# A graph layer on eight cores: x and the third unit of adj in smaller pieces, and the products with adj_lo behind those with adj_hi

## The chip, the cores and the metric

The kernel runs on all 8 cores of one Trainium2 chip, with no communication between them. The metric is the device time of the slowest core in microseconds (us). Each core has TensorE (PE, matmuls; its weight loads are PEld in the profile), VectorE (DVE), ScalarE (ACT), GpSimd (POOL) and SyncE (SP, which here issues most transfers).

## The reference

For x (8192 nodes by 128 features) and adj (8192 by 8192, float32):

```
pos = (adj > 0), neg = (adj < 0)
node = concat([pos @ x, neg @ x]) @ node_weight + node_bias
edge = (adj @ x) @ edge_weight + edge_bias
out  = layernorm(x + relu(node) + edge)
```

Each core computes 1024 rows of the output. So it reads 1024 rows of adj (32 MB) and all of x (4 MB).

## The kernel before

TensorE multiplies in a float32 form whose operands are rounded. To keep precision, each value is split into a rounded part and a rest: x into x_hi and x_lo, adj into adj_hi and adj_lo. ScalarE rounds (`round_x`, `round_adj`), VectorE subtracts (`split_x`, `split_adj`). VectorE also makes the mask adj > 0 (`mask_positive`). The negative part is only computed if adj has a negative value: ScalarE sums relu(-adj) of each unit (`add_up_negatives`, two units behind), and the second pass is skipped where the sum is zero, as it is with these inputs.

The core's rows are two blocks of 512 columns (adj is stored transposed). A *unit* is four tiles of 128 nodes by 512 columns, 1 MB. There are 16 units per block, 32 in all, and `work_order` takes them: the first six units of both blocks alternating, then the rest of block 0, then the rest of block 1. In the list of all 32 the index is g; "the third unit" is g = 2, the first with x's tiles 4 to 7, and "the fifth" is g = 4.

Each tile takes five products of 128 by 128 with 128 by 512: mask with x_hi and with x_lo (`times_mask`, L567 and L568), then adj_hi with x_hi, adj_lo with x_hi, adj_hi with x_lo (`times_adj`, L578 to L580). That is 20 per unit. The first units are loaded and worked on in pieces, so that the engines start early: `HEAD = [4, 4, 2, 2, 2]` gives four pieces of one tile for the units 0 and 1, and two pieces of two tiles for the units 2, 3 and 4. From unit 5 on the unit is one piece. TensorE does a piece's mask products first, then waits for `lo_ready` of the piece, then does its edge products.

x comes in pieces as well: `X_PIECES` gives 1, 3 and 4 tiles and then seven pieces of eight. `x_due` says at which piece of adj a piece of x is loaded, rounded and split: in unit 0 ahead of the piece of adj that needs it, later behind the last piece of the unit before.

The order of transfers is SP's program order in one queue. From unit 5 on each load waits until unit g - 5 has been split and its negatives added. VectorE's masks are in a ring of 2 units, adj_hi and adj_lo in a ring of 3. Each engine's program is in order: ScalarE does round_adj(g), x's piece if one is due, then the negatives of g - 2; VectorE does the mask, then adj_lo, then x_lo. In the last three units the edge products are done in two halves of 256 columns (`first_half`, `second_half`) so that the first half's projection and normalisation go on beside the second half.

Of the kernel before, what the change touches and what calls it, by code (L numbers as in the profile page):

```python
# [31 lines left out]
P = 128  # L32
COLS = 512
TILES = 4
# [5 lines left out]
EPS = 1e-5  # L40
NEG_SCALE = -(2.0 ** 64)
MIXED = 6
HEAD = [4, 4, 2, 2, 2]
NEG_LAG = 2
WARM_UP = 14
X_PIECES = [P, 3 * P, 4 * P] + [8 * P] * 7


def work_order(blocks, units):
# [15 lines left out]
def adj_resnorm(nc, adj, x, params, out):  # L65
    BLOCKS, UNITS = adj.shape[0], adj.shape[1]
    F = P
    SUBS = COLS // P
# [33 lines left out]
    def x_needed(g, t):  # L102

        return sum(unit < g or unit == g and tile <= t for unit, tile in x_first)

    with ExitStack() as stack:
# [130 lines left out]
        def x_due(g, i):  # L237


            if g == 0:  # L240
                t0, t1 = pieces(0)[i]
                return range(x_needed(0, t0 - 1), x_needed(0, t1 - 1))
            if i == len(pieces(g)) - 1 and g + 1 < ALL:
                return range(x_needed(g, TILES), x_needed(g + 1, TILES))
            return range(0)

# [6 lines left out]
        @block.sync  # L253
        def _(sp):
            def load_x(n):
                if n < X_HEAD:
                    sp.dma_start(x_raw(n), x_source(n)).then_inc(x_head_loaded[n], 16)  # L257
                    return
                if n - X_HEAD >= X_RING:

                    sp.wait_ge(x_lo_ready, n - X_RING + 1)
                sp.dma_start(x_raw(n), x_source(n)).then_inc(x_loaded[(n - X_HEAD) % X_RING], 16)

            def load_unit(g):
                if g >= RAW_RING:

                    sp.wait_ge(lo_ready, through(g - RAW_RING))
                    sp.wait_ge(negatives_added, g - RAW_RING + 1)
                sp.dma_start(raw[:, g % RAW_RING], adj_source(g, 0)).then_inc(raw_loaded[g % RAW_RING], 16)

            def load_in_pieces(g):
                for i, (t0, t1) in enumerate(pieces(g)):
                    if (g, i) == (0, 0):
                        continue
                    if g == 0:
                        for n in x_due(0, i):
                            load_x(n)
                    sp.dma_start(raw[:, g, cols(t0, t1)], adj_source(g, i)).then_inc(head_loaded[piece(g, i) - 1], 16)  # L278

            def store(b, s0, s1, nth):  # L280
                sp.wait_ge(normed_ready, nth)
                sp.dma_start(out[b, :, s0 * F:s1 * F], normed[:, s0:s1].rearrange("p s f -> p (s f)")).then_inc(stored, 16)

            for n in x_due(0, 0):
                load_x(n)
            for g in range(ALL):
                if g > 0:
                    for n in range(x_needed(g - 1, TILES), x_needed(g, TILES)):
                        load_x(n)
                if g < len(HEAD):  # L290
                    load_in_pieces(g)
                else:
                    load_unit(g)
                if g == RAW_RING:

                    sp.dma_start(params_sb[:].rearrange("p n f -> p (n f)"), params).then_inc(params_loaded, 16)
                if g == FIRST_DONE + STORE_AT:
                    store(*rounds[0], 1)
            for n in range(1, len(rounds) - 1):
                store(*rounds[n], n + 1)  # L300


            sp.wait_ge(flag_ready, 1)
            with sp.If(sp.value_load(none_negative[0:1, 0:1]) == 0):
                for k in range(ALL):
                    g = ALL + k
                    if k >= RAW_RING:

                        sp.wait_ge(mask_ready, through(g - RAW_RING))
                    n = len(pieces(order.index((k // UNITS, k % UNITS))))  # L310
                    sp.dma_start(raw[:, g % RAW_RING].rearrange("p (n w) -> p n w", n=n),
                                 adj[k // UNITS, k % UNITS].rearrange("(n p w) -> p n w", n=n, p=P)).then_inc(
                        raw_loaded[g % RAW_RING], 16)
                for n, span in enumerate(again):
                    store(*span, len(rounds) + n + 1)
                sp.wait_ge(stored, 16 * (len(rounds) + len(again)))
            with sp.Else():
                sp.wait_ge(stored, 16 * len(rounds))
# [11 lines left out]
        def _(act):  # L330
# [30 lines left out]
            for g in range(ALL):  # L361
                if g == FIRST_DONE + EVICT_AT:

                    act.wait_ge(split_used, through(FIRST_DONE - 1))
                    evict_edge(0)
                if g == FIRST_DONE + SQRT_AT:
                    sqrt_var(0, SUBS, 1)
                for i in range(len(pieces(g))):
                    if g == 0:
                        for n in x_due(g, i):  # L370
                            round_x(n)
                    round_adj(g, i)
                    if g > 0:
                        for n in x_due(g, i):
                            round_x(n)

                if g >= NEG_LAG:
                    add_up_negatives(g - NEG_LAG)
# [18 lines left out]
        def _(dve):  # L397
# [77 lines left out]
            dve.memset(warm[:], 0.0).then_inc(warm_set, 1)  # L475
            for g in range(ALL):
                for i in range(len(pieces(g))):
                    if g == 0:
                        for n in x_due(g, i):
                            split_x(n)  # L480
                    mask_positive(g, i)
                    split_adj(g, i)
                    if g > 0:
                        for n in x_due(g, i):
                            split_x(n)
                if g == BIAS_AT:
                    bias_x()
                if g == FIRST_DONE + EVICT_AT - 1:

                    dve.wait_ge(mask_used, through(FIRST_DONE - 1))  # L490
                    dve.tensor_copy(mask_support[:], mask_ps[0][:]).then_inc(mask_evicted, 1)
                if g == FIRST_DONE + SUM_AT:
                    add_node(0, 1)
                    dve.wait_ge(edge_projected, 1)
                    dve.wait_ge(node_added, 1)
                    add_edge(0)
                if g == FIRST_DONE + STATS_AT:
                    dve.wait_ge(edge_added, 1)
                    mean_and_var(0, SUBS)
                if g == FIRST_DONE + NORM_AT:  # L500
                    invert_std(0, SUBS, 1)
                    normalise(0, SUBS)
# [60 lines left out]
        def _(pe):  # L563
# [4 lines left out]
                    mm = pe.matmul(into[:], x_tile(x_lo, u, t), mask_unit[:, cols(t, t + 1)], start=False, stop=last)  # L568
                mm.then_inc(mask_used, 1)

            def times_adj(into, g, t0, t1, s0=0, s1=SUBS, first=False, last=False):

                u = order[g][1]
                rows = slice(s0 * P, s1 * P)
                for t in range(t0, t1):
                    hi = adj_hi[:, g % SPLIT_RING, cols(t, t + 1)][:, rows]
                    lo = adj_lo[:, g % SPLIT_RING, cols(t, t + 1)][:, rows]
                    pe.matmul(into[:, rows], x_tile(x_hi, u, t), hi, start=first and t == t0, stop=False)  # L578
                    pe.matmul(into[:, rows], x_tile(x_hi, u, t), lo, start=False, stop=False)  # L579
                    mm = pe.matmul(into[:, rows], x_tile(x_lo, u, t), hi, start=False, stop=last and t == t1 - 1)  # L580
                return mm

            def project(into, support, weights, s0=0, s1=SUBS, onto_sum=False):
# [28 lines left out]
            for g in range(SPLIT_FROM):  # L612
                b, u = order[g]
                for i, (t0, t1) in enumerate(pieces(g)):
                    pe.wait_ge(x_lo_ready, x_needed(g, t1 - 1))
                    pe.wait_ge(mask_ready, piece(g, i))
                    times_mask(mask_ps[b], mask[:, g % MASK_RING], u, t0, t1)
                    pe.wait_ge(lo_ready, piece(g, i))
                    times_adj(edge_ps[b], g, t0, t1, first=(u, t0) == (0, 0),
                              last=(b, u, t1) == (0, UNITS - 1, TILES)).then_inc(split_used, 1)  # L620
                if g == FIRST_DONE + PROJECT_AT:
                    pe.wait_ge(params_loaded, 16)
                    project_node(0)
                    project_edge(1)
# [3 lines left out]
                times_mask(mask_ps[LAST], mask[:, g % MASK_RING], order[g][1], 0, TILES)  # L628

            def first_half(g, last=False):  # L630
                pe.wait_ge(lo_ready, through(g))
                return times_adj(edge_ps[LAST], g, 0, TILES, 0, HALF, last=last)

            def second_half(g, first=False, last=False):
                return times_adj(rest_ps, g, 0, TILES, HALF, SUBS, first=first, last=last)

            pe.wait_ge(x_lo_ready, x_needed(ALL - 1, TILES))
            mask_whole(ALL - 3)
# [85 lines left out]
```

## Time and profile before

| | us |
|---|---|
| median of 3 runs | 165.03 (164.76 to 165.19) |
| profiled execution | 164.52 |
| its span (slowest core) | 162.7 |
| spans of the 8 cores | 162.0 to 162.7 |
| PE busy | 157.0 (96%) |
| PEld busy | 127.7 (78%) |
| DVE busy | 133.7 (82%) |
| ACT busy | 133.3 (82%) |

The span runs from the first to the last instruction of a core; the time of an execution has a little more around it. Busy time of PE counts a matmul while it is in the pipe, so the distance from one start to the next says more about its pace than the duration does. "Idle before, releaser" names what ended an engine's wait. All 8 cores run the same program on their own rows of adj.

### The profile page before, as it was taken

What the parts mean: (1) busy time and instruction counts of PE and PEld (TensorE: products, weight loads), DVE (VectorE), ACT (ScalarE), POOL (GpSimd) and SP (SyncE); (2) the same over time, 40 slices, a digit from 0 to 9 for tenths busy, and PEclk for the clock granted to TensorE, in tenths of its full rate; (3) what the DMA queues carried; (4) which work ended last, traced back from release to release, by engine and by line L of the source; (5) the groups of instructions that cost most, each with busy time, mean ns of one, the idle gap of its engine ahead of it and who ended that gap; (6) DMA issues with size and microseconds to landing.
All of it is one profiled execution on the core that took longest, in us unless ns stands there. A gap on an engine that the chain in (4) does not pass through costs nothing.

```text
span 162.7 us, 1964 instructions; the slowest of 8 cores (162.0 to 162.7 us)
## 1 busy us (share of the span) xinstructions
PE 157.0 (96%) x728; PEld 127.7 (78%) x728; DVE 133.7 (82%) x133; ACT 133.3 (82%) x122; POOL 0.8 (0%) x8
## 2 busy tenths in 40 slices
PE   7999999999999999999999999999999999999990
PEld 2568688878888888888888888888888888889990
DVE  0689989898899999999999987798777979984363
ACT  4475999999899999999999999889889099997100
POOL 1000000000000000000000000000000000000000
PEclk9999999999999999999999999999999999999999
DMA  5999999999889999999899777667666523500011
GB/s 122 203 314 315 358 337 308 306 306 320 260 230 329 305 311 305 332 318 338 294 364 290 264 264 246 248 246 258 252 258 222 197 109 109 213 0 0 0 36 38
DMA packets 8075, 38.75 MB, mean 238 GB/s; under 512 B 896, under 2 KB 1536, under 8 KB 4608
## 3 DMA queue, kind: packets, MB, share of 16 engines
q1 hardware_dynamic: 7776, 38.28, 72.2%
q10 hardware_dynamic: 288, 0.33, 0.7%
q8 instruction: 7, 0.11, 0.3%
q14 instruction: 4, 0.03, 0.1%
HBM read 38.08 MB, written 0.52 MB: 237 GB/s over the span
## 4 chain that ended last, share of the span: by engine, by line
PE 86%; DMA 6%; SPq 3%; DVE 2%; ACT 1%; issue 0%; DVEq 0%
PE edge_ps L578 17%; PE edge_ps L580 17%; PE edge_ps L579 17%; PE mask_ps L567 16%; PE mask_ps L568 16%; DMA raw<-adj 6%; SPq L278 2%; PE node_out_ps L586 1%; PE edge_out_ps L586 1%; SPq L257 1%; DVE adj_lo L417 1%; ACT adj_hi L348 1%; DVE normed L467 0%; DVE stats L529 0%; PE mask_ps L600 0%
## 5 line engine op out<-in xcount | busy, mean ns | idle before, releaser
L417 DVE TENSOR_TENSOR adj_lo<-raw,adj_hi 128x2048 fp32r<-128x2048 f32 (+2 forms) x41 | 74.7, 1821 | 7.3 <-ACT adj_hi L348 6.9
L348 ACT ACTIVATE adj_hi<-raw 128x2048 fp32r<-128x2048 f32 (+2 forms) x41 | 62.8, 1536 | 9.1 <-DMA raw<-adj 5.9
L339 ACT ACTIVATE relu_out<-raw 128x2048 bf16<-128x2048 f32 x32 | 60.6, 1894 | 0.0
L578 PE MATMUL edge_ps<-adj_hi,x_hi 128*128 128x512 f32 (+1 forms) x140 | 52.6, 376 | 0.5 <-DVE adj_lo L417 0.4
L580 PE MATMUL edge_ps<-adj_hi,x_lo 128*128 128x512 f32 (+1 forms) x140 | 52.0, 371 | 0.0
L579 PE MATMUL edge_ps<-adj_lo,x_hi 128*128 128x512 f32 (+1 forms) x140 | 52.0, 371 | 0.0
L567 PE MATMUL mask_ps<-mask,x_hi 128*128 128x512 f32 x128 | 50.2, 393 | 0.0
L568 PE MATMUL mask_ps<-mask,x_lo 128*128 128x512 f32 x128 | 49.9, 390 | 0.0
L410 DVE TENSOR_SCALAR mask<-raw 128x2048 fp32r<-128x2048 f32 (+2 forms) x41 | 40.5, 989 | 7.8 <-PE mask_ps L568 7.0
L578 PEld LDWEIGHTS edge_ps<-adj_hi,x_hi 128*128 128x128 f32 x140 | 26.4, 188 | 6.8 <-DVE adj_lo L417 2.4
L580 PEld LDWEIGHTS edge_ps<-adj_hi,x_lo 128*128 128x128 f32 x140 | 26.4, 188 | 4.6
L579 PEld LDWEIGHTS edge_ps<-adj_lo,x_hi 128*128 128x128 f32 x140 | 26.4, 188 | 4.5
L567 PEld LDWEIGHTS mask_ps<-mask,x_hi 128*128 128x128 f32 x128 | 24.0, 188 | 5.4 <-issue 0.4
L568 PEld LDWEIGHTS mask_ps<-mask,x_lo 128*128 128x128 f32 x128 | 24.0, 188 | 4.9
L355 ACT ACTIVATE std<-mean_var,eps_sb 128x2 f32<-128x2 f32 (+1 forms) x3 | 0.9, 296 | 10.5 <-DVE mean_var L458 10.5
L402 DVE TENSOR_TENSOR x_lo<-x_stage,x_hi 128x1024 fp32r<-128x1024 f32 x7 | 8.5, 1220 | 0.0
L333 ACT ACTIVATE x_hi<-x_stage 128x1024 fp32r<-128x1024 f32 x7 | 7.3, 1046 | 0.0
L611 PE MATMUL mask_ps<-warm 128*128 128x512 bf16 x14 | 5.5, 576 | 1.2 <-DVE warm L475 1.2
L339 ACT ACTIVATION_READ_ACCUMULATOR relu_out<-raw 128x1 f32 x32 | 6.0, 187 | 0.0
L611 PEld LDWEIGHTS mask_ps<-warm 128*128 128x128 bf16 x14 | 1.8, 138 | 4.3 <-issue 3.0
L402 DVE TENSOR_TENSOR x_lo<-x_own,x_hi 128x128 fp32r<-128x128 f32 (+2 forms) x3 | 1.5, 512 | 3.7 <-ACT x_hi L333 3.7
L351 ACT ACTIVATE edge_support<-edge_ps 128x512 f32<-128x512 f32 x2 | 1.2, 598 | 3.7 <-PE edge_ps L580 3.7
(37 smaller groups left out, 27.4 us busy)
## 6 DMA issues: line engine op xcount, KB each, us to landing
raw<-adj SPq DMA_DIRECT2D x27, 1024.0 KB, 6.9
x_stage<-x SPq DMA_DIRECT2D x7, 512.0 KB, 8.8
raw<-adj SPq DMA_DIRECT2D x6, 512.0 KB, 11.5
raw<-adj SPq DMA_DIRECT2D x7, 256.0 KB, 7.4
params_sb<-params SPq DMA_DIRECT2D x1, 320.0 KB, 8.6
raw<-adj ACTq DMA_DIRECT2D x1, 256.0 KB, 3.4
x_own<-x SPq DMA_DIRECT2D x1, 256.0 KB, 8.2
out<-normed SPq DMA_DIRECT2D x1, 256.0 KB, 2.1
```

What stands on the lines that cost most here:

```text
L333: act.activation(x_hi[:, slice(*x_pieces[n])], x_raw(n), ACT.Copy).then_inc(x_hi_ready, 1)
L339: act.activation(relu_out[:, g % 2], raw[:, g % RAW_RING], ACT.Relu, scale=NEG_SCALE, accum_out=neg_sums[:, g:g + 1]).then_inc(negatives_a ...
L348: act.activation(adj_hi[:, g % SPLIT_RING, span], raw[:, g % RAW_RING, span], ACT.Copy).then_inc(hi_ready, 1)
L402: dve.tensor_tensor(x_lo[:, span], x_raw(n), x_hi[:, span].bitcast(F32), ALU.subtract).then_inc(x_lo_ready, 1)
L410: dve.tensor_scalar(mask[:, g % MASK_RING, span], raw[:, g % RAW_RING, span], 0.0, None, ALU.is_gt).then_inc(mask_ready, 1)
L417: dve.tensor_tensor(adj_lo[:, g % SPLIT_RING, span], raw[:, g % RAW_RING, span], adj_hi[:, g % SPLIT_RING, span].bitcast(F32), ALU.subtrac ...
L567: pe.matmul(into[:], x_tile(x_hi, u, t), mask_unit[:, cols(t, t + 1)], start=first, stop=False)
L568: mm = pe.matmul(into[:], x_tile(x_lo, u, t), mask_unit[:, cols(t, t + 1)], start=False, stop=last)
L578: pe.matmul(into[:, rows], x_tile(x_hi, u, t), hi, start=first and t == t0, stop=False)
L579: pe.matmul(into[:, rows], x_tile(x_hi, u, t), lo, start=False, stop=False)
L580: mm = pe.matmul(into[:, rows], x_tile(x_lo, u, t), hi, start=False, stop=last and t == t1 - 1)
L611: pe.matmul(mask_ps[LAST][:], warm[:, 0:P], warm[:], start=True, stop=True)
```

## The change

Three edits. `HEAD` becomes `[4, 4, 4, 2, 2]`: unit 2 comes in four pieces of one tile. `X_PIECES` becomes 1, 1, 2, 2, 2 tiles and then the same seven pieces of eight, and the pieces of x that belong to unit 0 and to unit 2 (`X_BY_PIECE`) are loaded, rounded and split right ahead of the piece of adj that needs them. And `times_adj` does all products of a piece with adj_hi first, then waits for `lo_ready`, then does the products with adj_lo; the wait ahead of it is for `hi_ready` instead.

```diff
-HEAD = [4, 4, 2, 2, 2]
+HEAD = [4, 4, 4, 2, 2]
-X_PIECES = [P, 3 * P, 4 * P] + [8 * P] * 7
+X_PIECES = [P, P, 2 * P, 2 * P, 2 * P] + [8 * P] * 7
+X_BY_PIECE = (0, 2)
...
         def x_due(g, i):
-            if g == 0:
-                t0, t1 = pieces(0)[i]
-                return range(x_needed(0, t0 - 1), x_needed(0, t1 - 1))
-            if i == len(pieces(g)) - 1 and g + 1 < ALL:
+            if g in X_BY_PIECE:
+                t0, t1 = pieces(g)[i]
+                return range(x_needed(g, t0 - 1), x_needed(g, t1 - 1))
+            if i == len(pieces(g)) - 1 and g + 1 < ALL and g + 1 not in X_BY_PIECE:
                 return range(x_needed(g, TILES), x_needed(g + 1, TILES))
             return range(0)
...
-            def times_adj(into, g, t0, t1, s0=0, s1=SUBS, first=False, last=False):
+            def times_adj(into, g, t0, t1, lo_due, s0=0, s1=SUBS, first=False, last=False):
...
                 for t in range(t0, t1):
                     hi = adj_hi[:, g % SPLIT_RING, cols(t, t + 1)][:, rows]
+                    pe.matmul(into[:, rows], x_tile(x_hi, u, t), hi, start=first and t == t0, stop=False)
+                    pe.matmul(into[:, rows], x_tile(x_lo, u, t), hi, start=False, stop=False)
+                pe.wait_ge(lo_ready, lo_due)
+                for t in range(t0, t1):
                     lo = adj_lo[:, g % SPLIT_RING, cols(t, t + 1)][:, rows]
-                    pe.matmul(into[:, rows], x_tile(x_hi, u, t), hi, start=first and t == t0, stop=False)
-                    pe.matmul(into[:, rows], x_tile(x_hi, u, t), lo, start=False, stop=False)
-                    mm = pe.matmul(into[:, rows], x_tile(x_lo, u, t), hi, start=False, stop=last and t == t1 - 1)
+                    mm = pe.matmul(into[:, rows], x_tile(x_hi, u, t), lo, start=False, stop=last and t == t1 - 1)
                 return mm
...
                     times_mask(mask_ps[b], mask[:, g % MASK_RING], u, t0, t1)
-                    pe.wait_ge(lo_ready, piece(g, i))
-                    times_adj(edge_ps[b], g, t0, t1, first=(u, t0) == (0, 0),
+                    pe.wait_ge(hi_ready, piece(g, i))
+                    times_adj(edge_ps[b], g, t0, t1, piece(g, i), first=(u, t0) == (0, 0),
                               last=(b, u, t1) == (0, UNITS - 1, TILES)).then_inc(split_used, 1)
```

The loads, `round_x` and `split_x` test `g in X_BY_PIECE` where they tested `g == 0`. `first_half` waits for `hi_ready` and passes `through(g)` as `lo_due`; `second_half` passes it as well.

## Rows read from the trace of the kernel before

**Rows 1.** The page: its first line and its busy time by engine.

```profile
span 162.7 us, 1964 instructions; the slowest of 8 cores (162.0 to 162.7 us)
...
PE 157.0 (96%) x728; PEld 127.7 (78%) x728; DVE 133.7 (82%) x133; ACT 133.3 (82%) x122; POOL 0.8 (0%) x8
```

**Rows 2.** Windows: stretch, its length, busy us (instructions) per engine, clock, DMA, GB/s.

```profile
6.33:18.50 12.17, 11.67 (x48) 8.15 (x47) 10.36 (x19) 7.51 (x11) 0.00 (x0) 1.00 1.01 312
...
35.66:123.50 87.84, 87.84 (x397) 73.02 (x396) 78.63 (x50) 83.12 (x70) 0.00 (x0) 1.00 0.86 283
```

**Rows 3.** Timeline of PE: start us, us, engine, line, operation (idle before).

```profile
16.62 0.47 PE L567 MATMUL mask_ps<-mask,x_hi 128*128 128x512 f32 x1
16.93 0.40 PE L568 MATMUL mask_ps<-mask,x_lo 128*128 128x512 f32 x1
...
18.16 0.50 PE L578 MATMUL edge_ps<-adj_hi,x_hi 128*128 128x512 f32 x1 [0.36 <-DVE adj_lo L417]
...
26.47 0.39 PE L567 MATMUL mask_ps<-mask,x_hi 128*128 128x512 f32 x1
...
32.82 0.48 PE L578 MATMUL edge_ps<-adj_hi,x_hi 128*128 128x512 f32 x1
...
35.66 0.39 PE L567 MATMUL mask_ps<-mask,x_hi 128*128 128x512 f32 x1
```

**Rows 4.** Waits (us, times, longest): whole span first, then 6.3 to 34 us.

```profile
DVE mask L410 <- PE mask_ps L568: 7.0, 8, 1.1
...
ACT adj_hi L348 <- DMA raw<-adj: 4.7, 6, 1.6
PEld edge_ps L578 <- DVE adj_lo L417: 2.4, 5, 0.8
```

**Rows 5.** Timeline of ACT, third and fourth unit.

```profile
17.12 1.06 ACT L348 ACTIVATE adj_hi<-raw 128x1024 fp32r<-128x1024 f32 x1 [0.28 <-DMA raw<-adj]
18.08 1.90 ACT L339 ACTIVATE relu_out<-raw 128x2048 bf16<-128x2048 f32 x1
...
19.98 2.00 ACT L348 ACTIVATE adj_hi<-raw 128x1024 fp32r<-128x1024 f32 x2
```

**Rows 6.** Groups of ACT by form, 0 to 40 us: busy us, mean ns, idle before.

```profile
L348 ACT ACTIVATE adj_hi<-raw 128x512 fp32r<-128x512 f32 x8 | 5.1, 633 | 2.9 <-DMA raw<-adj 2.8
```

**Rows 7.** Windows of the loading, columns as in rows 2.

```profile
5.00:8.00 3.00, 3.00 (x13) 1.83 (x11) 1.96 (x4) 1.16 (x2) 0.00 (x0) 1.00 1.05 234
...
10.00:13.00 3.00, 2.86 (x13) 1.91 (x12) 2.76 (x7) 2.61 (x5) 0.00 (x0) 1.00 1.11 328
...
17.00:21.60 4.60, 4.24 (x19) 3.16 (x18) 3.99 (x5) 4.48 (x5) 0.00 (x0) 1.00 1.01 354
```

**Rows 8.** Timeline of DVE: a mask of unit 0, then units 2 to 5.

```profile
9.82 0.43 DVE L410 TENSOR_SCALAR mask<-raw 128x512 fp32r<-128x512 f32 x1 [0.24 <-DMA raw<-adj]
...
15.78 0.70 DVE L410 TENSOR_SCALAR mask<-raw 128x1024 fp32r<-128x1024 f32 x1 [0.25 <-DMA raw<-adj]
...
21.05 1.23 DVE L417 TENSOR_TENSOR adj_lo<-raw,adj_hi 128x1024 fp32r<-128x1024 f32 x1 [0.61 <-ACT adj_hi L348]
...
23.93 1.22 DVE L402 TENSOR_TENSOR x_lo<-x_stage,x_hi 128x1024 fp32r<-128x1024 f32 x1
25.07 0.69 DVE L410 TENSOR_SCALAR mask<-raw 128x1024 fp32r<-128x1024 f32 x1
...
28.68 1.22 DVE L410 TENSOR_SCALAR mask<-raw 128x2048 fp32r<-128x2048 f32 x1
```

**Rows 9.** Timelines of DVE and PE: the ninth unit's mask, made and used.

```profile
41.78 1.23 DVE L410 TENSOR_SCALAR mask<-raw 128x2048 fp32r<-128x2048 f32 x1
...
44.72 0.39 PE L567 MATMUL mask_ps<-mask,x_hi 128*128 128x512 f32 x1
```

**Rows 10.** Core 6, timelines: mask of the fifth unit, first product of the seventh.

```profile
24.93 0.69 DVE L410 TENSOR_SCALAR mask<-raw 128x1024 fp32r<-128x1024 f32 x1
...
35.54 0.39 PE L567 MATMUL mask_ps<-mask,x_hi 128*128 128x512 f32 x1
```

More of the change, by code:

```diff
@@ L274, in load_in_pieces @@
                         continue
-                    if g == 0:
-                        for n in x_due(0, i):
+                    if g in X_BY_PIECE:
+                        for n in x_due(g, i):
                             load_x(n)
@@ L286, in _ @@
             for g in range(ALL):
-                if g > 0:
+                if g not in X_BY_PIECE:
                     for n in range(x_needed(g - 1, TILES), x_needed(g, TILES)):
@@ L368, in _ @@
                 for i in range(len(pieces(g))):
-                    if g == 0:
+                    if g in X_BY_PIECE:
                         for n in x_due(g, i):
@@ L372, in _ @@
                     round_adj(g, i)
-                    if g > 0:
+                    if g not in X_BY_PIECE:
                         for n in x_due(g, i):
@@ L477, in _ @@
                 for i in range(len(pieces(g))):
-                    if g == 0:
+                    if g in X_BY_PIECE:
                         for n in x_due(g, i):
@@ L482, in _ @@
                     split_adj(g, i)
-                    if g > 0:
+                    if g not in X_BY_PIECE:
                         for n in x_due(g, i):
@@ L630, in first_half @@
             def first_half(g, last=False):
-                pe.wait_ge(lo_ready, through(g))
-                return times_adj(edge_ps[LAST], g, 0, TILES, 0, HALF, last=last)
+                pe.wait_ge(hi_ready, through(g))
+                return times_adj(edge_ps[LAST], g, 0, TILES, through(g), 0, HALF, last=last)
             def second_half(g, first=False, last=False):
-                return times_adj(rest_ps, g, 0, TILES, HALF, SUBS, first=first, last=last)
+                return times_adj(rest_ps, g, 0, TILES, through(g), HALF, SUBS, first=first, last=last)
             pe.wait_ge(x_lo_ready, x_needed(ALL - 1, TILES))
```

## The prediction

> **What bounds the kernel now.** I read the page's first lines, then the busy time by stage, then TensorE's own timeline, and only then the two engines that feed it. The page puts TensorE at 157.0 of 162.7 us, and all cores end within 0.7 us of each other [rows 1]. By stage, TensorE misses 0.50 us between 6.33 and 18.50 us, and from 35.66 to 123.50 it misses nothing [rows 2]. Busy time hides a part of the loss, since a matmul is also counted while it waits in the pipe. Spacing shows it. In the undisturbed run from 26.47 to 32.82 us stand the 20 products of the fifth unit and 8 mask products of the sixth, 6.35 us / 28 = 0.227 us each [rows 3]. The first six units run from 6.33 us, where the first product on data starts and the stretch in [rows 2] is cut, to 35.66; they hold 120 products, 27.2 us at that spacing, but took 29.33. So 2.1 us are lost ahead of the seventh unit and nearly nothing behind it, and only those 2.1 us can be won by a change of order or of piece size. Clock is no part of it: the granted clock is 1.00 in every stage (the upper level, 2.4 GHz) [rows 2].
>
> What ends the waits: in this stretch TensorE's edge weights waited 2.4 us for adj_lo, and ScalarE's rounding to adj_hi, which adj_lo is made from, waited 4.7 us for the transfers of adj [rows 4]. The largest single hole is at the third unit: mask products at 16.62, first edge product at 18.16, though four products of mask fill only 0.91 us [rows 3].
>
> **The change, part by part**, all on core 3, the slowest.
>
> (1) Lo behind hi. Today a piece's first edge product waits for adj_lo; afterwards it waits for adj_hi, and adj_lo is due only when all products with adj_hi are done. For a piece of one tile that moves adj_lo's due time from 2 to 4 products behind the piece's start (0.45 us), for two tiles from 4 to 8 (0.91 us), for four tiles from 8 to 16 (1.81 us). The number of products, weight loads and bytes is unchanged. This removes every wait whose name is adj_lo, among them the 0.12 us that the sixth unit loses (32.82 to 35.66 is 2.84 us where 12 products take 2.72) [rows 3]. TensorE gets one more wait instruction per piece. The 28 products from 26.47 us on have three such borders with satisfied waits inside and still average 0.227 us, so I take 0. The tail's half-width products have six such waits and no row that shows one inside a run; from below 0, from above 0.08 us each (a blip of the size of the restart below), 0.5 us. I take 0, because they are satisfied like those.
>
> (2) Small pieces of x and of the third unit. ScalarE rounds a whole piece before VectorE can split it. With the third unit in two pieces, the last one starts at 17.12 us, when it lands, and takes 1.06 [rows 5]. In four pieces the last costs 0.63 [rows 6]: 0.43 us less behind the landing. Against this, its rows and those of x get shorter. Stretches with the short rows of the first two units moved 328 GB/s, those with longer ones 354 [rows 7]: for the 1.05 MB of the unit 3.20 instead of 2.96 us, 0.24 us, and for x, whose 0.52 MB are in five pieces instead of three, I add 0.06. The last piece then lands at about 17.4 instead of 17.12. The lower bound is no delay. The upper is the 234 GB/s of the stretch 5 to 8 us: x's third piece and the unit, 1.31 MB, came in 4.4 us up to 17.12 and would need 5.6, a delay of 1.2 us. I take 0.3 since by then the transfers run at the rate of the near rows, not at that of the start. SP's issues grow by 4 (2 of x, 2 of adj), some 0.5 us each; they run many us ahead of the landings, and nothing is queued behind them that is due sooner, so 0.
>
> The Trainium skill, page "DMA: Bandwidth & Descriptors", section "Measured (HBM→SBUF, 128 partitions, SWDGE, issued from GpSimd)", advises batches of 1 MiB and calls transfers under 64 KB dominated by descriptors, with 138 GB/s for 64 KB. That speaks against this change; by its figure two new pieces of x would each take about 0.5 us of their own where they don't overlap, and my delay would be near 1 us instead of 0.3 (an estimate from that page). The rows of 256 KB pieces at 328 GB/s speak for overlap, since a queue of them moves nearly as much as larger ones [rows 7].
>
> (3) What is late next. If no feeder moved and TensorE never waited for adj_lo, the next limit is the mask of the fifth unit's first half. Its chain runs over both engines: last piece of unit three rounded, the negatives of unit one summed (18.08), unit four rounded (19.98, first half by 20.98) [rows 5]; then VectorE without a pause: adj_lo from 21.05, the next mask, adj_lo, the large piece of x at 23.93, and the mask from 25.07 to 25.76 [rows 8]. That is 7.58 us from the end of the last rounding (18.18) to 25.76, and the change shortens none of it. Afterwards: landing 17.4 + 0.63 + 7.58 = 25.6 to 25.7; I take 25.65.
>
> Is TensorE there by then? The first unit's last tile still waits for its landing: mask ready at 9.82 + 0.43 = 10.25 [rows 8]. From there 25 products (its own and unit two's) follow without a wait for adj_lo: 10.25 + 0.22 for the restart (worked out below) + 25 x 0.227 = 16.15, where unit three starts instead of at 16.62. It then runs, with unit four, 40 products without a hole (its four masks come at least 0.3 us ahead of need if pieces land 0.7 us apart): 16.15 + 40 x 0.227 = 25.2. So TensorE waits about 0.45 us for that mask. A restart after a wait costs more than the wait: the mask of unit three was ready at 16.48 (15.78 + 0.70) [rows 8], the product began at 16.62 and the next came 0.31 instead of 0.23 us later [rows 3], together 0.22. Unit five therefore counts from 25.65 + 0.22 = 25.87, against 26.47 today, and unit seven starts at 25.87 + 40 x 0.227 = 34.94 instead of 35.66. **Gain 0.72 us.** The mask of unit six, ready today at 29.90 [rows 8], is due at 25.87 + 4.53 = 30.40, so it doesn't wait.
>
> Does it arrive at the end? The tightest later point is the ninth unit: mask ready at 43.01, used at 44.72 [rows 9]. That is 1.7 us in hand, more than the gain; adj_lo no longer binds. VectorE's masks waited 7.0 us for TensorE in eight waits, and none of the eight lies before 34 us [rows 4], so later on the feeders follow TensorE, and the steps of the end move with it. Core 6, equally long, gives the same: mask at 24.93 + 0.69 = 25.62, unit seven at 35.54; 35.54 - (25.62 - 0.1 + 0.22 + 9.07) = 0.73 [rows 10]. The slowest core gains 0.7.
>
> **The sum.** The profiled execution took 164.52 us, 1.8 around its span of 162.7; it becomes 162.0 + 1.8 = 163.8. The median of the runs is 165.03, 0.5 above the profiled one; the forecast on it is 165.03 - 0.7 = **164.3 us**.
>
> **Rivals.** (A) The landings keep their pace or gain, and the chain moves up too: last landing at 17.0 or before, mask at 25.2, no wait at unit five. Then unit seven starts at 25.2 + 9.07 = 34.3: gain 1.35, time 163.7. For it: transfers are at full share from 8 us on, so the same bytes could come at the same time. Against: shorter rows. (B) The small transfers cost more, and the change loses. The gain is 18.1 us less the landing of the unit's last piece (0.72 at 17.4), so it is nothing at 18.1 and decides for slower from there on; with the upper bound, landing at 18.3, the later rounding, negatives and masks all move, and the kernel takes 165.2. For it: the first 8 us moved far less than later ones [rows 7]. Against: those are the start-up of the queues. (C) The order does what it says but the gain is given back at the end, in waits inside the half-width products (0.5 us): 164.8, no change that can be told. (D) A partial loss: landing at 17.7 to 18.0, gain 0.1 to 0.4, 164.8 again.
>
> **Chances.** Forecast (164.0 to 164.5) 0.47, A 0.17, B 0.11, C 0.08, D 0.17. What a measurement can tell from no change is about 0.3%, 0.5 us, so the bounds are 164.5 and 165.5. Faster by more: all of A and nearly all of the forecast, 0.63. Within: C, D and the milder half of B, 0.31. Slower by more needs a landing past 18.6 us, beyond my upper bound of 18.3: 0.06. The range that holds 8 in 10: 163.6 to 165.0.
>
> **What would show it.** Right: no wait of edge products for adj_lo in the first 35 us; unit three from its mask on without a hole, start near 16.15; the last piece of it landing near 17.4, rounded in 0.63; the mask of unit five ready near 25.65 and TensorE waiting about half a us for it; unit seven at 34.9; the half-width products of the end as closely spaced as now. Wrong: that last landing past 17.7, a mask of unit nine later than TensorE, or products at the borders spaced wider than 0.23 us.

## The result, and the profile after

The changed kernel takes 164.53 us (median of 22 runs, 164.03 to 165.11), the kernel before 165.01 (22 runs). The ratio is 0.9967 with a 95% interval of 0.9954 to 0.9980: 0.3% faster, 0.5 us, where 164.3 and 0.7 us had been forecast. Ratios and mean spans leave out executions in the chip's slower state (the cores of a die longer at a lower granted clock), which among the kernels below befell one of the twelve of "split early" (168.04 us; its median is 164.27 without it).

The profiled execution took 165.11 us, the longest of the 22: its slowest core, 7, ends 0.8 us behind the next. The first line of the page and its busy times, then two cores:

```profile
span 163.0 us, 1984 instructions; the slowest of 8 cores (161.6 to 163.0 us)
PE 155.8 (96%) x728; PEld 127.6 (78%) x728; DVE 133.7 (82%) x139; ACT 133.5 (82%) x126; POOL 0.8 (0%) x8
...
core 3: 162.1 us, clock 0.996
...
core 7: 163.0 us, clock 0.994
```

Core 3 is the core that the forecast was worked out on. Six of its rows (start us, us; L568 is now the line of the mask's first product) start the third tile of unit one, the units three, four and five, the second half of unit five, and unit seven:

```profile
8.85 0.47 PE L568 MATMUL mask_ps<-mask,x_hi 128*128 128x512 f32 x1 [0.81 <-DVE mask L411]
...
15.89 0.39 PE L568 MATMUL mask_ps<-mask,x_hi 128*128 128x512 f32 x1
...
20.45 0.47 PE L568 MATMUL mask_ps<-mask,x_hi 128*128 128x512 f32 x1
...
25.55 0.47 PE L568 MATMUL mask_ps<-mask,x_hi 128*128 128x512 f32 x1 [0.26 <-DVE mask L411]
...
28.06 0.47 PE L568 MATMUL mask_ps<-mask,x_hi 128*128 128x512 f32 x1
...
34.98 0.39 PE L568 MATMUL mask_ps<-mask,x_hi 128*128 128x512 f32 x1
```

The hole of [rows 3] at the third unit is gone: from 15.89 to 20.45 us are 4.56 us for 20 products. The fifth unit starts at 25.55, having waited for its mask, and the seventh at 34.98 where it was 35.66. ScalarE and VectorE on the same core, against [rows 5] and [rows 8]:

```profile
17.19 0.64 ACT L349 ACTIVATE adj_hi<-raw 128x512 fp32r<-128x512 f32 x1 [0.39 <-DMA raw<-adj]
17.73 1.90 ACT L340 ACTIVATE relu_out<-raw 128x2048 bf16<-128x2048 f32 x1
...
20.86 1.06 ACT L349 ACTIVATE adj_hi<-raw 128x1024 fp32r<-128x1024 f32 x1 [0.19 <-DMA raw<-adj]
22.14 1.06 ACT L334 ACTIVATE x_hi<-x_stage 128x1024 fp32r<-128x1024 f32 x1 [0.22 <-DMA x_stage<-x]
...
25.01 2.00 ACT L349 ACTIVATE adj_hi<-raw 128x1024 fp32r<-128x1024 f32 x2
```

```profile
24.72 0.69 DVE L411 TENSOR_SCALAR mask<-raw 128x1024 fp32r<-128x1024 f32 x1
26.08 1.23 DVE L418 TENSOR_TENSOR adj_lo<-raw,adj_hi 128x1024 fp32r<-128x1024 f32 x1 [0.68 <-ACT adj_hi L349]
27.23 0.69 DVE L411 TENSOR_SCALAR mask<-raw 128x1024 fp32r<-128x1024 f32 x1
```

The third unit's last rounding ends at 17.83 and the mask of unit five at 25.41: 7.58 us, to the digit what it was. On core 7 that last rounding began at 18.50, and its seventh unit at 36.02. Its row before the change, then its row after:

```profile
16.50 1.06 ACT L348 ACTIVATE adj_hi<-raw 128x1024 fp32r<-128x1024 f32 x1 [0.38 <-DMA raw<-adj]
...
18.50 0.63 ACT L349 ACTIVATE adj_hi<-raw 128x512 fp32r<-128x512 f32 x1 [1.05 <-DMA raw<-adj]
```

From the seventh unit's start to the end of the span core 3 takes 127.1 us (162.1 - 34.98), before 127.0 (162.7 - 35.66); in the mean of the eight cores it is 127.1 in both. So nothing is given back later. The waits of core 3 from 6.3 to 34 us, against [rows 4], show what took the place of adj_lo:

```profile
PEld mask_ps L568 <- DVE x_lo L403: 1.9, 2, 1.2
...
PE mask_ps L568 <- DVE mask L411: 1.1, 2, 0.8
...
PEld edge_ps L583 <- DVE adj_lo L418: 0.2, 1, 0.2
```

Each of the first two lines counts one wait in the first unit, whose third tile (8.85) comes late because of x's small third piece, and one at unit five. What the early one costs further on is small: unit three starts at 15.94 us in the mean of the cores where x has its old pieces ("order + third unit" below), and at 16.01 and 16.33 in the two profiles of the changed kernel.

### The profile page after: what moved, and what is told of

Same layout as the page of the kernel before. It is cut to its first block, busy times and chain, and to the rows that moved or that the text cites. A ratio compares the mean times of both kernels' runs of the same rounds, so it can differ in the third digit from the quotient of the medians.

```text
span 163.0 us, 1984 instructions; the slowest of 8 cores (161.6 to 163.0 us)
## 1 busy us (share of the span) xinstructions
PE 155.8 (96%) x728; PEld 127.6 (78%) x728; DVE 133.7 (82%) x139; ACT 133.5 (82%) x126; POOL 0.8 (0%) x8
## 4 chain that ended last, share of the span: by engine, by line
PE 81%; DMA 5%; SPq 5%; issue 3%; DVE 3%; ACT 1%; DVEq 0%
PE mask_ps L568 16%; PE edge_ps L583 16%; PE edge_ps L579 16%; PE edge_ps L578 16%; PE mask_ps L569 16%; DMA raw<-adj 5%; SPq L279 4%; SPq L258 1%; PE node_out_ps L589 1%; PE edge_out_ps L589 1%; DVE mask L411 1%; DVE x_lo L403 1%; ACT adj_hi L349 1%; ACT relu_out L340 1%; DVE normed L468 0%
## 5 line engine op out<-in xcount | busy, mean ns | idle before, releaser
L568 PE MATMUL mask_ps<-mask,x_hi 128*128 128x512 f32 x128 | 50.4, 394 | 2.0 <-DVE mask L411 2.0
L578 PE MATMUL edge_ps<-adj_hi,x_hi 128*128 128x512 f32 (+1 forms) x140 | 51.3, 372 | 0.0
L579 PE MATMUL edge_ps<-adj_hi,x_lo 128*128 128x512 f32 (+1 forms) x140 | 51.1, 371 | 0.0
L583 PE MATMUL edge_ps<-adj_lo,x_hi 128*128 128x512 f32 (+1 forms) x140 | 36.8, 372 | 0.0
L568 PEld LDWEIGHTS mask_ps<-mask,x_hi 128*128 128x128 f32 x128 | 24.0, 188 | 8.3 <-issue 2.7
L583 PEld LDWEIGHTS edge_ps<-adj_lo,x_hi 128*128 128x128 f32 x140 | 25.0, 188 | 4.9 <-DVE adj_lo L418 0.4
L614 PE MATMUL mask_ps<-warm 128*128 128x512 bf16 x14 | 4.6, 497 | 1.2 <-DVE warm L476 1.2
L403 DVE TENSOR_TENSOR x_lo<-x_own,x_hi 128x256 fp32r<-128x256 f32 (+1 forms) x5 | 1.8, 368 | 4.0 <-ACT x_hi L334 4.0
```

Source lines behind the costliest of these rows:

```text
L403: dve.tensor_tensor(x_lo[:, span], x_raw(n), x_hi[:, span].bitcast(F32), ALU.subtract).then_inc(x_lo_ready, 1)
L568: pe.matmul(into[:], x_tile(x_hi, u, t), mask_unit[:, cols(t, t + 1)], start=first, stop=False)
L583: mm = pe.matmul(into[:, rows], x_tile(x_hi, u, t), lo, start=False, stop=last and t == t1 - 1)
```

## The experiments

The theory under test: TensorE's seventh unit starts when the mask of unit five allows it, and that mask comes 7.58 us after the third unit's last piece is rounded. So the order of the products brings the gain, and the small pieces trade a shorter rounding against a later landing. The main rival: the pieces bring it, since the largest hole stood at the third unit. The table gives for each kernel its median, the mean over eight cores of the profiled execution of three events (the last rounding of unit three begins; mask of unit five ready; unit seven starts), and two means over the runs that are compared: the slowest core's span, and what the execution takes outside it.

```
kernel              median  rounding  mask five  unit seven  span    outside
before              165.0   16.63     25.27      35.25       163.2   1.81
changed             164.53  17.40     25.61      35.04       162.5   2.02
changed, again      164.52  17.14     25.40      34.92       162.6   2.01
order only          164.08  16.43     25.07      34.48       162.4   1.79
order only, again   164.05  16.56     25.20      34.59       162.3   1.82
 + spare semaphores 164.11  17.03     25.67      34.99       162.4   1.78
 + used semaphores  164.15  16.47     25.10      34.46       162.5   1.82
pieces only         165.50  17.11     25.33      35.67       163.5   2.02
order + third unit  164.47  16.51     24.72      34.30       162.4   2.18
order + x           164.62  16.66     25.33      34.73       162.6   2.04
changed, x by ACT   164.49  17.28     25.49      34.98       162.8   1.97
changed, masks 1st  164.35  17.40     25.62      34.97       162.4   2.01
split + masks       164.84  16.85     24.96      35.01       163.0   1.79
split early         164.32  16.71     24.82      34.42       162.7   1.80
```

The event columns come from one profiled execution each, and that of the kernel before was one of its faster ones (164.52 against a median of 165.0). Between the profiles its mean core gained only 0.2 us (162.4 to 162.1); over the runs with spans on record the mean core went from 162.6 to 162.0. So the row of the kernel before understates what the others gained.

**Order only, and pieces only.**

```diff
-HEAD = [4, 4, 4, 2, 2]
-X_PIECES = [P, P, 2 * P, 2 * P, 2 * P] + [8 * P] * 7
-X_BY_PIECE = (0, 2)
+HEAD = [4, 4, 2, 2, 2]
+X_PIECES = [P, 3 * P, 4 * P] + [8 * P] * 7
+X_BY_PIECE = (0,)
```

> Only the order of the products is changed (adj_hi first, adj_lo behind); pieces of x and of the third unit are as before. Theory: what sets unit seven's start is the mask of the fifth unit, ready 7.58 us after the third unit's last rounding ends, and that doesn't depend on the pieces unless landings move. Mask of unit five ready near 25.3 us in the mean of the cores as in the kernel before, TensorE's unit seven 0.6 to 0.8 us earlier than before: 0.5 to 0.8 us faster, as much as the whole change or more. Rival (the pieces bring it): most of the gain comes from closing the hole at the third unit, which the order alone only halves: 0 to 0.2 us faster.

Measured: 164.08 us, ratio 0.9957 (0.9934 to 0.9980). The pieces-only kernel has the changed pieces and the old body of `times_adj`:

```diff
+                pe.wait_ge(lo_ready, lo_due)
                 for t in range(t0, t1):
...
+                    pe.matmul(into[:, rows], x_tile(x_hi, u, t), hi, start=first and t == t0, stop=False)
+                    pe.matmul(into[:, rows], x_tile(x_hi, u, t), lo, start=False, stop=False)
+                    mm = pe.matmul(into[:, rows], x_tile(x_lo, u, t), hi, start=False, stop=last and t == t1 - 1)
```

> Only the pieces (x in 1, 1, 2, 2, 2 tiles, third unit in four) with the old order of the products. Theory: the last piece of unit three lands about 0.8 us later and is rounded 0.4 us quicker, so masks and adj_lo of units four to six are 0.3 us later, and with the old order TensorE waits for adj_lo there: from no change to 0.3 us slower. Rival (the pieces bring it): 0.3 to 0.5 us faster.

Measured: 165.50 us, ratio 1.0032 (1.0011 to 1.0053): slower, at 0.5 us by the medians even beyond the 0.3 expected. 0.3 of it is inside the slowest core's span, 0.2 outside. The rival falls on both. The waits of the pieces-only kernel's core 3 from 6.3 to 34 us name what the order removes:

```profile
DVE adj_lo L418 <- ACT adj_hi L349: 2.2, 4, 1.1
PEld edge_ps L580 <- ACT adj_hi L349: 2.0, 3, 1.0
...
PE edge_ps L580 <- DVE adj_lo L418: 0.9, 2, 0.6
```

TensorE's edge products stand behind both engines in turn, and closing the hole at unit three only brings TensorE to the next such wait sooner. In the order-only kernel, core 2 (the slowest of its profile), mask of unit five by VectorE and its use by TensorE:

```profile
24.52 0.69 DVE L411 TENSOR_SCALAR mask<-raw 128x1024 fp32r<-128x1024 f32 x1
```

```profile
25.49 0.40 PE L568 MATMUL mask_ps<-mask,x_hi 128*128 128x512 f32 x1
25.97 0.40 PE L568 MATMUL mask_ps<-mask,x_hi 128*128 128x512 f32 x1
```

Ready at 25.21, used at 25.49: TensorE comes just behind it. In the mean of the cores it starts unit four at 20.71, and with 20 products, 4.53 us, it can't start unit five before 25.24; it does at 25.33, with the mask ready at 25.07. So in this kernel the mask has already stopped being what unit five waits for, and the theory above describes the changed kernel, not this one.

**Which of the two kinds of pieces.** Order with the third unit in four pieces and x as before:

```diff
-X_PIECES = [P, P, 2 * P, 2 * P, 2 * P] + [8 * P] * 7
+X_PIECES = [P, 3 * P, 4 * P] + [8 * P] * 7
```

> The changed kernel with x in its old pieces (1, 3, 4 tiles); third unit in four pieces, new order. If the late landing comes from x's small transfers, which leave the queue short of bytes in the first us, the last piece of unit three lands near 17.0 in the mean of the cores instead of 17.4 and the kernel is 0.2 to 0.4 us faster than the changed one (0.7 to 0.9 faster than before). If it comes from the shorter rows of the third unit, the landing stays at 17.3 to 17.4 and the time is that of the changed kernel.

And x in small pieces with the third unit in two:

```diff
-HEAD = [4, 4, 4, 2, 2]
+HEAD = [4, 4, 2, 2, 2]
```

> The changed kernel with the third unit in two pieces as before; x in small pieces, new order. If x's small transfers make the landing late: last piece at 17.2 to 17.4 in the mean, rounded in 1.06 us, mask of unit five 0.4 us later than in the changed kernel, so 0.1 to 0.3 us faster than before only. If the third unit's shorter rows do: last landing near 16.8, mask of unit five as in the changed kernel, 0.5 us faster than before.

Measured: 164.47 us, 0.9967 (0.9943 to 0.9992), and 164.62, 0.9974 (0.9957 to 0.9990). In their one profile the third unit's four pieces alone do what they were made for: landing as with the old pieces (16.51), rounding ended 0.35 us sooner than in order only, unit seven at 34.30, the earliest of all kernels. Over all its runs, though, the slowest core's span (162.4) is no shorter than order only's (162.3 and 162.4). x's small pieces alone bring nothing inside the span (34.73 against 34.46 to 34.59 of order only, the spare-semaphore run apart). Each expectation named one kind as the culprit, and neither is it alone. Only the two together, in five profiles, land at 17.11 to 17.40; five profiles with the old pieces and the old loading order lie at 16.43 to 17.03, so one profile alone tells a landing to some 0.3 us. But both kernels lose 0.2 to 0.4 us *outside* the span, which the forecast carried over unchanged. The time outside is steady: nine runs in ten lie within 0.1 us of their kernel's mean (the changed kernel's between 1.83 and 2.14), so differences of 0.2 between the means are plain.

**Is it the semaphores?** Kernels with more pieces use 2 or 4 more of them. First four that nothing uses, then four that transfers count on, both on order only:

```diff
+        spare = [semaphore(f"spare_{n}") for n in range(4)]
```

> The order-only kernel with four more semaphores that nothing uses. The time outside the slowest core's span was 1.8 us in the kernel before and the order-only one and 2.0 to 2.2 in every kernel with more pieces, which also has 2 or 4 more semaphores. If semaphores cost at the start or end of an execution, this one is at 2.0 us outside and 0.2 us slower than order only (164.3); if it is anything else about the pieces (issues, code), it stays at 1.8 and 164.1. The span is that of order only by both.

```diff
+        own_loaded = [semaphore(f"own_loaded_{n}") for n in range(4)]
...
+                landed = own_loaded[g - RAW_RING] if g < RAW_RING + 4 else raw_loaded[g % RAW_RING]
+                sp.dma_start(raw[:, g % RAW_RING], adj_source(g, 0)).then_inc(landed, 16)
```

> Order only, with four more semaphores that are used: the transfers of units five to eight (from 0) count on semaphores of their own. No more transfers, pieces or products. If semaphores counted by transfers cost outside the span, the time outside is 2.0 us and the kernel 164.3; if not, 1.8 and 164.1, as order only, and the 0.2 us belong to the added pieces themselves.

Measured: 164.11 us (0.9948, 0.9931 to 0.9966) and 164.15 (0.9946, 0.9925 to 0.9968), 1.78 and 1.82 outside. Neither costs. So the 0.2 us come with the added pieces of the first units and not with semaphores alone; what about the pieces costs it stays open.

**Is the late landing one of issue?** SP issues one transfer each 0.45 us and more, however small: in the changed kernel the first pieces of x and adj, 64 to 256 KB, at 0.74, 1.18, 1.65, 2.11 and 2.58 us on core 3. x's second and third piece by ScalarE's queue instead:

```diff
+            for n in X_BY_ACT:
+                act.dma_start(x_raw(n), x_source(n)).then_inc(x_head_loaded[n], 16)
```

> The changed kernel with x's second and third piece issued by ScalarE's queue, so SP's issues of adj come 0.9 us earlier. If the late landing of unit three's last piece (17.4 in the mean) comes from SP issuing too few bytes per issue at the start, it lands at 16.6 to 16.9 and the kernel is 0.3 us or more faster than the changed one. If it comes from shorter rows in the transfers, it stays at 17.3 or later and so does the time.

Measured: 164.49 us, 0.9990 (0.9967 to 1.0013), landing 17.28. This doesn't settle it. SP's first issues of adj moved up by 0.5 to 1.1 us, but later ones hardly: unit three's last piece was issued at 8.88 us on core 3 where the changed kernel issued it at 8.87 (before: 6.54). And x's two pieces landed later than from SP's queue, at 6.73 and 8.42 us in the mean instead of 4.39 and 7.25, so unit three started at 16.78 instead of 16.01.

The other explanation is that shorter rows move fewer bytes. The traces speak against it as the main cause. Core 7, where the landing moved most, before and after, columns as in [rows 2]:

```profile
12.50:17.00 4.50, 4.50 (x21) 3.72 (x21) 4.00 (x7) 2.72 (x4) 0.00 (x0) 1.00 1.02 331
```

```profile
12.50:17.00 4.50, 4.50 (x21) 3.73 (x20) 4.50 (x11) 3.15 (x7) 0.00 (x0) 1.00 1.05 317
```

That is 4% less in 4.5 us, worth 0.2 us, where the landing moved by 2.0. In the mean of the cores this stretch moved 329 GB/s before, 327 and 333 in the two profiles of the changed kernel. Until unit two's last piece lands, at 12.4 to 13.0 us, no kernel is late; the delay arises in the 1.31 MB behind it (four tiles of x and unit three), which take 4.2 to 4.8 us with both kinds of small pieces and 3.7 to 4.3 with the old ones. So bytes keep coming at nearly the same rate, but the last of this unit's come later among them. Why is open.

**The next wait.** In the changed kernel core 3 loses a second time at 28.06: the mask of unit five's second half stands behind adj_lo of its first (27.23 above), which waited 0.68 us for ScalarE. Both masks first:

```diff
+                if g in MASKS_FIRST:
+                    for i in range(len(pieces(g))):
+                        mask_positive(g, i)
```

> The changed kernel with both masks of the fifth unit made ahead of its adj_lo. Theory: the mask of unit five's first half is ready when it was (7.58 us behind the last rounding), but the second wait, for the mask of its second half behind adj_lo, goes: unit seven starts 9.07 us plus 0.08 of restart behind unit five instead of 9.28, so 0.1 to 0.2 us faster than the changed kernel. Rival (adj_lo is what TensorE is short of): adj_lo of unit five comes 0.6 us later, its first products are held up, and it is 0.1 to 0.3 us slower than the changed kernel.

Measured: 164.35 us, 0.9965 (0.9951 to 0.9979), a median 0.18 below the changed kernel's, though the ratios don't part them. On core 3 the two masks now run without a pause ahead of both adj_lo:

```profile
24.95 1.29 DVE L412 TENSOR_SCALAR mask<-raw 128x1024 fp32r<-128x1024 f32 x2
26.16 2.36 DVE L419 TENSOR_TENSOR adj_lo<-raw,adj_hi 128x1024 fp32r<-128x1024 f32 x2
```

Mean from unit five's start to unit seven's: 34.97 - 25.76 = 9.21 against 9.28. The rival, that adj_lo is what TensorE lacks, would have lost time; it didn't. (The changed kernel's second profile has 9.33, so 0.07 to 0.12 is all that this is worth.)

**Shorten the chain.** Order only, masks first, and x's first large piece as two of four tiles:

```diff
-X_PIECES = [P, P, 2 * P, 2 * P, 2 * P] + [8 * P] * 7
+X_PIECES = [P, 3 * P, 4 * P, 4 * P, 4 * P] + [8 * P] * 6
```

> Order only, with x's first large piece of eight tiles split in two of four, and both masks of the fifth unit made ahead of its adj_lo. Theory: the chain to the mask of unit five falls from 7.58 to about 7.05 us (x_lo 0.69 instead of 1.22), so it is ready near 24.5 us, ahead of TensorE, and the waits at units five and six go; what is left are the landings of the first unit. Unit seven at 34.3 in the mean of the cores instead of 34.5: 0.15 to 0.25 us faster than order only, 0.9 to 1.1 than before. Rival (the chain isn't what binds TensorE there): unit seven stays at 34.5.

Measured: 164.84 us, 0.9989 (0.9970 to 1.0007): a miss, 0.75 us behind order only. The mask came as expected (24.96, 7.05 us behind the rounding's end), but the second piece was issued at 21.04 us, behind the sixth unit and params, and ScalarE, whose program is in order, stood for it. Core 3:

```profile
31.90 0.63 ACT L336 ACTIVATE x_hi<-x_stage 128x512 fp32r<-128x512 f32 x1 [1.49 <-DMA x_stage<-x]
32.44 1.90 ACT L342 ACTIVATE relu_out<-raw 128x2048 bf16<-128x2048 f32 x1
...
34.52 1.92 ACT L351 ACTIVATE adj_hi<-raw 128x2048 fp32r<-128x2048 f32 x1
```

In the kernel before, the last of these three stood at 32.29. The repair loads that piece ahead of the sixth unit:

```diff
+                    first = x_needed(g - 1, TILES) if g != 6 else x_needed(6, TILES)
+                    for n in range(first, x_needed(6 if g == 5 else g, TILES)):
                         load_x(n)
```

> As the order-split-masks kernel (new order; x's first large piece as two of four tiles; both masks of unit five ahead of its adj_lo), but the second of the two pieces is loaded ahead of the sixth unit instead of behind it. There it landed at 31.9 us on core 3, with ScalarE waiting 1.5 us for it and holding up the seventh unit. If that late landing was the reason that it was no faster than before, unit seven of TensorE now starts at 34.2 to 34.4 us in the mean of the cores (order only: 34.5) and the kernel takes 163.9 to 164.1. If the split itself costs, it stays near 164.8.

Measured: 164.32 us, 0.9964 (0.9940 to 0.9988): a miss again, where 163.9 to 164.1 was expected. ScalarE's stall is gone (the same rounding at 29.39, no idle before) and unit seven starts at 34.42, yet the time is no better than order only. TensorE starts unit four at 20.81 in the mean, and 20.81 + 4.53 = 25.34 is where it starts unit five (25.35), though the mask has been ready since 24.82. So with a shorter chain TensorE itself is the limit from unit four on, as it nearly was in order only, and what is left to win lies in the first three units.

```profile
29.39 0.62 ACT L337 ACTIVATE x_hi<-x_stage 128x512 fp32r<-128x512 f32 x1
```

**Both again, on one chip.** Order only:

> The order-only kernel again, beside the changed kernel on one chip. By the theory 0.3 to 0.5 us faster than the changed one: 0.2 of it inside the spans (third unit's last piece lands earlier), 0.2 outside them.

The changed kernel:

> The changed kernel again, on the same chip as order only: 164.4 to 164.6 us, 2.0 us outside the span, third unit's last piece landing at 17.1 to 17.4 us in the mean of the cores against 16.4 to 17.0 for order only. Rival (its late landing was chance): 16.7 and the time of order only plus 0.2.

Measured: 164.05 us, 0.9943 (0.9920 to 0.9967), and 164.52, 0.9964 (0.9945 to 0.9983), landing 16.56 and 17.14. With this, order only has been timed three times (the spare semaphores do nothing) at 164.05 to 164.11, and the changed kernel twice at 164.52 and 164.53. The order alone beats both kernels of this case: 0.9 us below the kernel before, 0.4 below the changed one. The intervals of the two ratios overlap, but on this one chip six of the seven runs of order only lie below 164.3 us and one of the changed kernel's twelve. Of the 0.4, 0.2 is outside the spans; the slowest core's span differs by another 0.1 to 0.2. Part of that is the mask of unit five, 0.2 to 0.5 us later in the two profiles of the changed kernel than in the two of order only.

## Why the prediction was right, and where it missed

The direction was right, and so was the mechanism of steps 1 and 3; the size was 0.7 us against 0.5. Step 2's landing and step 4's constant missed. By its steps:

(1) *Lo behind hi.* Right. adj_lo hardly ends a wait of TensorE (0.2 us on core 3, 2.4 before), the rows at the borders are as closely spaced as elsewhere, and the tail's added waits cost nothing: 127.1 against 127.0 us on core 3. That this step, not the pieces, carries the gain wasn't said in the forecast; the two halves alone show it (0.9 us faster, 0.5 slower).

(2) *Small pieces.* The rounding's 0.43 us was right (1.06 to 0.64 on core 3). The landing was mis-sized, and the reason given for it isn't what the traces show. It was put at 0.3 us late because shorter rows would move 328 GB/s instead of 354; core 3, the latest core before, moved by only 0.07 (17.12 to 17.19), but the mean of the cores moved by 0.77 in one profile and 0.51 in the other. Working on one core hid it: its landing before was the latest of the eight, 0.5 above their mean, so the delay looked small on the very core that the sum was made for, and another core became the slowest. The rates don't carry the reason: the stretch that holds unit three moved 329 GB/s before and 327 to 333 after in the mean of the cores. And the 354 was not the rate of unit three's longer rows in the kernel before; from 13 to 17 us, up to their landing, its core 3 moved 311. That the queue holds nothing due sooner was wrong as well: unit four's second half (20.86) and x's large piece (22.14) came late too, and ScalarE waited for both. The prediction's other estimate, from the 138 GB/s that the Trainium skill gives for 64 KB in "DMA: Bandwidth & Descriptors" ("Measured (HBM→SBUF, 128 partitions, SWDGE, issued from GpSimd)"), was a delay near 1 us. The mean of 0.5 to 0.8 lies between that estimate and the 0.3 taken, core 3's 0.07 below both and core 7's 2.0 (16.50 to 18.50) above.

(3) *What is late next.* Right in what binds: the mask of unit five, at 25.41 (25.65 forecast), TensorE waiting for it, unit seven at 34.98 (34.94). That the last figure fits to 0.04 us is luck, since two misses of about 0.24 each cancelled. The landing was 0.2 earlier there than put. And a second wait was overlooked, for the mask of unit five's *second* half: behind the two late landings ScalarE's roundings of unit five began at 25.01 (before: 24.71, although unit four's now begin 0.36 sooner, at 19.62), adj_lo followed them, and that mask was ready only at 27.92. TensorE used it at 28.06, and the next product came 0.30 later, where 25.55 + 0.08 + 10 x 0.227 = 27.90 had been possible. The unit-three start of 15.89 (16.15 forecast) came from a last tile of unit one that was ready at 9.94 instead of 10.25; the absence of holes behind it was right.

(4) *The sum.* The slowest core's span fell by 0.7 us in the mean of the runs (163.2 to 162.5), as forecast; as the landings came out otherwise than put, that this agrees to 0.1 us is in part luck. The 1.8 us around the span had been carried over as a constant; it became 2.0. That step failed, and it is most of the difference between 0.7 and 0.5.

Of the rivals, A (no later landing) is not what happened here. The third unit's pieces alone do land on time, but their unit seven is 0.95 us earlier in the mean (35.25 to 34.30) where A had 1.35, and their time is 164.47, not 163.7. B's later landing exists, at about half of its 1.2 us, and the small pieces by themselves do lose. C is refuted. D's time, 164.8, wasn't reached, though a landing beyond its 17.7 to 18.0 was seen on core 7.

## What to carry to other kernels

Where one engine waits for the last of several results, put the products that need that result behind all that don't, before cutting transfers finer: here it cost nothing, and it was worth more alone than with the finer pieces. Work out a landing on all cores, not on the one that happens to be slowest, and don't take it from the rate of the queue alone. And a piece split off must be issued where it will be needed in time by the engine that rounds it, since an in-order engine passes its wait on to everything behind it.

## What the runs showed that wasn't expected

The time outside the slowest core's span is a property of the kernel, within 0.1 us of its mean in nine runs of ten: 1.8 us with the old pieces, 2.0 to 2.2 with one or both kinds of smaller pieces in the first units, and 1.8 again where x's large piece is split on a shared semaphore. Four more semaphores, unused or used, didn't change it. Its cause is open. And the chain of 7.58 us from the third unit's last rounding to the fifth unit's mask held in the means of the before, changed and order-only kernels alike (17.69 to 25.27, 18.03 to 25.61, 17.50 to 25.07), so a stretch of two busy engines with fixed work can be used in a sum as one number.
